# Moving one of two gate caps from VectorE to GpSimd in a two-layer gated linear attention kernel, with all hand-written engine orders rewritten

## The chip, the cores and the metric

The kernel runs on the 8 cores of one Trainium2 chip. Each core works on its own share and writes its own part of the output; no core waits for another. The metric is the time on the device, in microseconds, of the slowest core.

## What is computed

The input x is (4, 32, 128, 64) in float32. The block has two layers of one form: the first ("intra") runs along the last axis, the second ("inter") along the axis of 128. A layer normalises over the 32 channels, stacks two neighbouring positions into 64 features, runs gated linear attention with 4 heads of 32 on them, folds the result back by a transposed convolution of width 2 and adds its own input.

```python
def _gla(x, Wq, Wk, Wv, Wg1, Wg2, Wr, gn, Wo):
    q = x @ Wq * Dk ** (-0.5); k = x @ Wk; v = x @ Wv
    gk = jax.nn.log_sigmoid(x @ Wg1 @ Wg2) / 32.0
    ...                                   # chunks of 32 positions
    gc = jnp.cumsum(gk, axis=2)
    q_i = q * jnp.exp(gc); k_i = k * jnp.exp(-gc)
    ...                                   # masked scores, times v, and a carried state
    o = o / jnp.sqrt(jnp.mean(o * o, -1, keepdims=True) + EPS) * gn.reshape(H, Dv)
    r = x @ Wr
    o = o.reshape(N, L, H * Dv) * (r * jax.nn.sigmoid(r))
    return o @ Wo
```

The line with `jax.nn.sigmoid(r)` is the output gate. The line with `log_sigmoid` is the decay gate.

## The kernel before, in words

A core's work is cut into 16 groups of 512 tokens, 8 for each layer. The projections of layer 0 run in 16 half groups (kh 0 to 15, two to a group), those of layer 1 in 8 more (kh 16 to 23). Attention within a window is one masked product, so nothing is carried from group to group.

For each kh: TensorE projects the decay gate (`project_z`, lines 884 and 885) and v (`project_v`, 894 and 895). ScalarE takes the exponential (`gate_exp`, 445), VectorE caps it at 2^60 (`cap_gate`, 658), ScalarE takes the logarithm (`gate_log`, 465), VectorE forms the gate (`max_gate`, 665) and its 16-bit upper part (`split_gate_hi`, 672), and GpSimd the lower part (`split_gate_lo`, 387; for kh 0 and 16 it is VectorE, 679). TensorE sums both (`sum_gate`, 931 and 932), ScalarE exponentiates (`decay_exp_q`, `decay_exp_k`, 476 and 482), TensorE projects q and k (900, 901), VectorE multiplies (`decay_q` 696, `decay_k` 710).

For each group g: scores on TensorE (`scores0` 949, `scores_early` 986, `scores_late` 1005), a mask on VectorE (`mask_scores`, 721 and 728), attention on TensorE (`attend0` 967, `attend_early` 1025, `attend_late` 1043), its square on ScalarE (`square_o`, 513), the mean square on TensorE (1052), its logarithm on ScalarE (`log_ms`, 521). The output gate: `project_r` on TensorE, `exp_r` (488) and `copy_r` (494) on ScalarE, `cap_exp_r` on VectorE (736: the minimum with 2^60, from the tile er to the tile ecap), `sigmoid_log` on ScalarE (502, to rln). Then VectorE adds both logarithms (`factor_log`, 752), ScalarE exponentiates (`factor`, 532), VectorE has multiplied output by r (`out_r`, 743), and GpSimd multiplies the two (`gated_out`, 397). The heads (1069, 1079, 1107) and the stores to Y, ZA and ZB (776, 781, 786) end a piece of a layer. At the turn from layer 0 to layer 1, pieces 1 to 3 of Y are stored and normalised chunk by chunk: `mean_x` and `var_x` (852), `center` (635), `square_x` (415), `log_x` (419), `exp_x` (425), `norm_x` (644), `split_hi` (430), `split_lo` (650).

The order of the work is written out by hand as one list of calls for each engine (TensorE, VectorE, ScalarE, GpSimd and the SyncE queue, which issues all loads of the token tiles F, the spreads of q and the stores). Each call waits on semaphore counts, then issues. An engine runs its list in order, so a call that waits holds up all that follow it. `keep_clock(n, bank)` (848) is n products of `ones32` with itself, whose result nobody reads; in the trace one such dummy is two matrix records. The kernel before has 13 of them: 8 near 12.6 us, 3 before 25 us and 2 at the turn.

er and ecap are single tiles; rln has two. `exp_r(g)` waits until `cap_exp_r(g - 1)` is done, `cap_exp_r(g)` until `sigmoid_log(g - 1)` is done.

Of the kernel before, what the change touches and what calls it, by code (L numbers as in the profile page):

```python
# [16 lines left out]
ALU = mybir.AluOpType  # L17
# [42 lines left out]
DMA = 16  # L60
# [67 lines left out]
def build(nc, x, xres, const, layers, out):  # L128
    ctx = ExitStack()
    with ctx:  # L130
# [174 lines left out]
        def _(sp):  # L305
# [67 lines left out]
            load_group(9); load_group(10); load_group(11); load_group(12); load_group(13); load_group(14)  # L373
            load_group(15); store_late(0); store_early(); store_late(1); store_late(2); store_late(3)
# [3 lines left out]
        def _(pool):  # L378
# [20 lines left out]
            split_gate_lo(1); split_gate_lo(2); split_gate_lo(3); split_gate_lo(4); split_gate_lo(5); split_gate_lo(6)  # L399
            split_gate_lo(7); split_gate_lo(8); gated_out(0); split_gate_lo(9); split_gate_lo(10); gated_out(1)  # L400
            split_gate_lo(11); split_gate_lo(12); gated_out(2); split_gate_lo(13); gated_out(3); split_gate_lo(14)
            gated_out(4); split_gate_lo(15); gated_out(5); gated_out(6); split_gate_lo(17); split_gate_lo(18)
            split_gate_lo(19); split_gate_lo(20); gated_out(8); split_gate_lo(21); gated_out(9); split_gate_lo(22)
            gated_out(10); split_gate_lo(23); gated_out(11); gated_out(12); gated_out(13); gated_out(14)

        @block.scalar
        def _(act):
# [141 lines left out]
            square_x(2); gate_log(0); copy_v(0); log_x(2); gate_exp(1); exp_x(2); gate_log(1); copy_v(1); decay_exp_q(0)  # L549
            decay_exp_k(0); gate_exp(2); copy_v(2); gate_log(2); decay_exp_q(1); decay_exp_k(1); square_x(3)  # L550
            gate_exp(3); split_hi(2); gate_log(3); log_x(3); exp_x(3); decay_exp_q(2); gate_exp(4); decay_exp_k(2)
            gate_log(4); copy_v(3); exp_r(0); copy_r(0); gate_exp(5); decay_exp_q(3); copy_v(4); decay_exp_k(3)
            gate_log(5); split_hi(3); copy_v(5); decay_exp_q(4); gate_exp(6); decay_exp_k(4); gate_log(6)
            sigmoid_log(0); square_o(0); exp_r(1); copy_r(1); gate_exp(7); copy_v(6); decay_exp_q(5); gate_log(7)
            decay_exp_k(5); copy_v(7); sigmoid_log(1); gate_exp(8); decay_exp_q(6); decay_exp_k(6); gate_log(8)
            exp_r(2); copy_r(2); log_ms(0); gate_exp(9); copy_v(8); decay_exp_q(7); gate_log(9); decay_exp_k(7)
            square_o(1); decay_exp_q(8); decay_exp_k(8); gate_exp(10); factor(0); copy_v(9); gate_log(10); exp_r(3)
            copy_r(3); log_ms(1); gate_exp(11); decay_exp_q(9); copy_v(10); gate_log(11); decay_exp_k(9); square_o(2)
            factor(1); sigmoid_log(2); gate_exp(12); decay_exp_q(10); decay_exp_k(10); log_ms(2); copy_v(11)
            gate_log(12); exp_r(4); square_o(3); copy_r(4); gate_exp(13); decay_exp_q(11); sigmoid_log(3); gate_log(13)  # L560
# [7 lines left out]
            copy_shared(); gate_exp(17); factor(7); gate_log(17); copy_v(16); decay_exp_q(16); gate_exp(18)
            decay_exp_k(16); square_x(7); gate_log(18); decay_exp_q(17); log_x(7); decay_exp_k(17); copy_v(17); exp_r(8)
            copy_r(8); exp_x(7); gate_exp(19); decay_exp_q(18); decay_exp_k(18); gate_log(19); split_hi(7); exp_r(9)  # L570
            square_o(8); copy_hi(2); copy_r(9); sigmoid_log(8); copy_v(18); log_ms(8); gate_exp(20); gate_log(20)
            decay_exp_q(19); decay_exp_k(19); square_o(9); factor(8); exp_r(10); sigmoid_log(9); gate_exp(21)
            copy_r(10); log_ms(9); decay_exp_q(20); gate_log(21); decay_exp_k(20); factor(9); sigmoid_log(10)
            copy_v(19); exp_r(11); square_o(10); gate_exp(22); copy_r(11); copy_v(20); sigmoid_log(11); gate_log(22)
            log_ms(10); decay_exp_q(21); decay_exp_k(21); gate_exp(23); exp_r(12); copy_r(12); square_o(11); copy_v(21)
            decay_exp_q(22); decay_exp_k(22); gate_log(23); factor(10); copy_v(22); log_ms(11); exp_r(13); copy_r(13)
            square_o(12); sigmoid_log(12); sigmoid_log(13); factor(11); decay_exp_q(23); decay_exp_k(23); log_ms(12)
            keep_edges(); square_o(13); exp_r(14); factor(12); log_ms(13); sigmoid_log(14); copy_r(14); square_o(14)
            factor(13); copy_v(23); exp_r(15); copy_r(15); log_ms(14); sigmoid_log(15); square_o(15); factor(14)
# [3 lines left out]
        def _(dve):  # L583
# [212 lines left out]
            prepare_norm(0); center(0); center(1); copy_gate_weight(0, pC); norm_x(0); weights_hi(0); norm_x(1)  # L796
            split_lo(0); weights_lo(0); prepare_norm(1); copy_lo(0); split_lo(1); prepare_sums(0); center(2)
            cap_gate(0); copy_lo(1); prepare_head(0, pHead[0]); max_gate(0); copy_gate_weight(1, pO); split_gate_hi(0)
            prepare_sums(1); split_gate_lo(0); prepare_sums(2); cap_gate(1); prepare_head(1, pHead[1]); max_gate(1)
            split_gate_hi(1); decay_q(0); decay_k(0); cap_gate(2); center(3); max_gate(2); norm_x(2); weights_hi(1)  # L800
            split_gate_hi(2); cap_gate(3); decay_k(1); decay_q(1); max_gate(3); norm_x(3); split_gate_hi(3); cap_gate(4)
            decay_q(2); decay_k(2); max_gate(4); split_lo(2); cap_exp_r(0); split_gate_hi(4); cap_gate(5); decay_q(3)
            mask_scores(0, 0); max_gate(5); mask_scores(0, 1); decay_q(4); cap_gate(6); split_lo(3); split_gate_hi(5)
            max_gate(6); decay_k(3); out_r(0); cap_exp_r(1); split_gate_hi(6); cap_gate(7); mask_scores(1, 0)
            max_gate(7); decay_k(4); mask_scores(1, 1); cap_gate(8); decay_q(5); split_gate_hi(7); max_gate(8)
            decay_k(5); decay_q(6); cap_exp_r(2); split_gate_hi(8); cap_gate(9); decay_k(6); decay_q(7); max_gate(9)
            factor_log(0); decay_k(7); split_gate_hi(9); out_r(1); decay_q(8); cap_gate(10); mask_scores(2, 0)
# [25 lines left out]
        def _(pe):  # L833
# [399 lines left out]
```

## Time and profile before

| what | value |
|---|---|
| median of 3 runs | 177.53 us (176.22 to 178.15) |
| the profiled execution's own time | 177.58 us |
| its span on the slowest core (core 2) | 175.7 us |
| spans of the 8 cores in it | 171.2 to 175.7 us |
| TensorE busy | 153.9 us (88%) |
| VectorE busy | 146.1 us (83%) |
| ScalarE busy | 138.7 us (79%) |
| GpSimd busy | 47.7 us (27%) |

The span runs from a core's first to its last instruction; the time of the execution is 1.9 us more. In rows of the trace, PE is TensorE, PEld its weight loads, DVE VectorE, ACT ScalarE, POOL GpSimd. An instruction's duration holds its latency: neighbours on one engine overlap, and the distance of their starts is what each costs the engine.

### The profile page before, as it was taken

What the parts mean: (1) busy time and instruction counts of PE and PEld (TensorE: products, weight loads), DVE (VectorE), ACT (ScalarE), POOL (GpSimd) and SP (SyncE); (2) the same over time, 40 slices, a digit from 0 to 9 for tenths busy, and PEclk for the clock granted to TensorE, in tenths of its full rate; (3) what the DMA queues carried; (4) which work ended last, traced back from release to release, by engine and by line L of the source; (5) the groups of instructions that cost most, each with busy time, mean ns of one, the idle gap of its engine ahead of it and who ended that gap; (6) DMA issues with size and microseconds to landing.
All of it is one profiled execution on the core that took longest, in us unless ns stands there. A gap on an engine that the chain in (4) does not pass through costs nothing.

```text
span 175.7 us, 8118 instructions; the slowest of 8 cores (171.2 to 175.7 us)
## 1 busy us (share of the span) xinstructions
PE 153.9 (88%) x3410; PEld 108.5 (62%) x3410; DVE 146.1 (83%) x259; ACT 138.7 (79%) x267; POOL 47.7 (27%) x46
## 2 busy tenths in 40 slices
PE   1989888999899787999998688999999999998990
PEld 1557576776587655766655474766666776655750
DVE  5369898999999986999989739999799789886670
ACT  2289889999999786787896259999899979756850
POOL 6000024413235522255223000222142324213220
PEclk9999999999999999999999858999999999999998
DMA  6834541025454310202011221002121100000021
GB/s 136 215 130 135 95 83 46 11 63 91 75 94 80 68 28 9 60 0 52 17 28 43 39 48 29 6 7 40 16 32 20 18 4 4 6 6 4 4 81 46
DMA packets 27429, 8.64 MB, mean 49 GB/s; under 512 B 24512, under 2 KB 25504, under 8 KB 27392
## 3 DMA queue, kind: packets, MB, share of 16 engines
q1 hardware_dynamic: 26800, 7.41, 20.4%
q8 instruction: 27, 0.44, 1.1%
q10 hardware_dynamic: 416, 0.35, 0.8%
q0 software_dynamic: 176, 0.35, 0.7%
q14 instruction: 10, 0.08, 0.2%
HBM read 2.63 MB, written 0.52 MB: 18 GB/s over the span
## 4 chain that ended last, share of the span: by engine, by line
PE 65%; ACT 14%; issue 11%; DVE 6%; DMA 2%; ACTq 0%; DVEq 0%
PE pAO L1052 6%; PE pAO L967 5%; PE pAO L949 4%; PE pQK L900 4%; PE pAO L1005 4%; PE pGV L884 4%; PE pQK L901 4%; PE pC L931 3%; PE pGV L894 3%; PE pGV L885 3%; PE pAO L1043 2%; PE pGV L895 2%; PE pAO L986 2%; PE pC L932 2%; PE pAO L1025 2%
## 5 line engine op out<-in xcount | busy, mean ns | idle before, releaser
L387 POOL TENSOR_TENSOR gate_lo<-gate,gate_hi 128x512 f16<-128x512 f32 x22 | 26.7, 1214 | 83.2 <-DVE gate_hi L672 81.2
L397 POOL TENSOR_TENSOR og<-o_r,fac 128x512 f32<-128x512 f32 x14 | 18.4, 1314 | 37.0 <-ACT fac L532 21.2
L721 DVE TENSOR_TENSOR AT<-pAO,CONST 128x1024 f32<-128x1024 f32 x16 | 19.2, 1214 | 0.0
L445 ACT ACTIVATE gexp<-pGV 128x512 f32<-128x512 f32 x24 | 14.3, 598 | 5.9 <-PE pGV L885 5.5
L900 PE MATMUL pQK<-F,Whi 128*128 128x512 f16 (+1 forms) x48 | 16.6, 346 | 1.0 <-DVE QI L696 0.9
L665 DVE SCALAR_TENSOR_TENSOR gate<-pGV,gln 128x512 f32<-128x512 f32 x24 | 16.4, 685 | 1.0 <-ACT gln L465 0.8
L728 DVE TENSOR_TENSOR AT<-pAO,CONST 128x1024 f32<-128x1024 f32 x12 | 14.6, 1220 | 3.1 <-PE pAO L1005 3.1
L884 PE MATMUL pGV<-Whi,F 128*128 128x128 f16 x96 | 13.9, 223 | 3.1 <-DVE gate L665 1.2
L901 PE MATMUL pQK<-F,Wlo 128*128 128x512 f16 (+1 forms) x48 | 16.4, 344 | 0.0
L465 ACT ACTIVATE gln<-gcap 128x512 f32<-128x512 f32 x24 | 15.1, 631 | 0.7 <-DVE gcap L658 0.5
L885 PE MATMUL pGV<-Wlo,F 128*128 128x128 f16 x96 | 13.9, 223 | 1.5 <-issue 1.5
L895 PE MATMUL pGV<-Wlo,F 128*128 128x128 f16 x96 | 13.7, 223 | 0.8 <-issue 0.8
L482 ACT ACTIVATE ek<-pC 128x512 f32<-128x512 f32 x24 | 14.3, 598 | 0.0
L658 DVE TENSOR_SCALAR gcap<-gexp 128x512 f32<-128x512 f32 x24 | 10.5, 438 | 4.6 <-ACT gexp L445 4.3
L884 PEld LDWEIGHTS pGV<-Whi,F 128*128 128x128 f16 x96 | 9.3, 99 | 8.2 <-issue 5.9
L894 PE MATMUL pGV<-Whi,F 128*128 128x128 f16 x96 | 13.9, 223 | 0.4 <-ACT v L459 0.3
L931 PE MATMUL pC<-tri,gate_hi 128*128 128x128 f16 x96 | 13.3, 219 | 0.7 <-POOL gate_lo L387 0.3
L513 ACT ACTIVATE osq<-pAO 128x512 f32<-128x512 f32 x16 | 9.6, 602 | 4.7 <-PE pAO L1043 2.4
L932 PE MATMUL pC<-tri,gate_lo 128*128 128x128 f16 x96 | 13.3, 219 | 0.0
L1052 PE MATMUL pAO<-osq,ones 128*128 128x512 f32 x24 | 13.1, 627 | 0.0
L752 DVE SCALAR_TENSOR_TENSOR fac_ln<-rln,msln 128x512 f32<-128x512 f32 x14 | 10.0, 715 | 3.3 <-ACT msln L521 3.2
L696 DVE TENSOR_TENSOR QI<-pQK,eq 128x256 f32<-128x256 f32 (+1 forms) x24 | 12.1, 506 | 0.7 <-PE pQK L901 0.3
(161 smaller groups left out, 411.1 us busy)
## 6 DMA issues: line engine op xcount, KB each, us to landing
Qbd<-QI SPq DMA_DIRECT2D x28, 64.0 KB, 2.0
X<-in_x SPq DMA_DIRECT2D x4, 260.0 KB, 6.3
F<-U0hi SPq DMA_DIRECT2D x14, 64.0 KB, 2.4
F<-U0lo SPq DMA_DIRECT2D x14, 64.0 KB, 2.5
XRES<-in_xres SPq DMA_DIRECT2D x1, 512.0 KB, 3.9
F<-U SPq DMA_DIRECT2D x16, 32.0 KB, 2.0
F<-UL SPq DMA_DIRECT2D x12, 32.0 KB, 2.5
CONST<-in_const SPq DMA_DIRECT2D x1, 336.0 KB, 7.9
```

The costliest lines, as they stand in the source:

```text
L387: nc.gpsimd.tensor_tensor(gate_lo[kh % 2][:], gate[kh % 2][:], gate_hi[kh % 2][:], ALU.subtract).then_inc(gate_lo_ready, 1)
L397: nc.gpsimd.tensor_tensor(og[:, g % PG, :], o_r[g % 2][:], fac[:], ALU.mult).then_inc(og_ready, 1)
L721: nc.vector.tensor_tensor(to[:].rearrange("p (a w q) -> p a w q", w=2, q=OWN), pA[:, x, :].rearrange("p (a q) -> p a q", q=OWN).unsqueeze( ...
L884: nc.tensor.matmul(pGV[:, 0, j], tok, Whi[n][:, 0, :], start=True, stop=False)
L885: last = nc.tensor.matmul(pGV[:, 0, j], tok, Wlo[n][:, 0, :], start=False, stop=True)
L894: nc.tensor.matmul(pGV[:, 1, j], tok, Whi[n][:, 1, :], start=True, stop=False)
L895: last = nc.tensor.matmul(pGV[:, 1, j], tok, Wlo[n][:, 1, :], start=False, stop=True)
L900: nc.tensor.matmul(to, Whi[n][:, m, :], moving, start=True, stop=False)
L901: return nc.tensor.matmul(to, Wlo[n][:, m, :], moving, start=False, stop=True)
L931: nc.tensor.matmul(o, gate_hi[kh % 2][:, j, :], tri[n][:], start=True, stop=False)
L932: last = nc.tensor.matmul(o, gate_lo[kh % 2][:, j, :], tri[n][:], start=False, stop=True)
L1052: nc.tensor.matmul(p_ms(g), ones32[:], osq[:], start=True, stop=True).then_inc(ms_done, 1)
```

## The change

`cap_exp_r` leaves VectorE's list and enters GpSimd's, 16 calls. It becomes one instruction with two operations (minimum with 2^60, maximum with 0; er is an exponential, so the maximum alters nothing). Its waits are the same. All five lists are in a new order, by a planner whose cost for any 256 TensorE records has a higher floor. There are 20 dummies in place of 13. SyncE loses one wait.

```diff
@@ sync
-            load_group(5); spread_q(2)
-            sp.wait_ge(k_done, 6)
-            load_group(6); spread_q(3); load_group(7); spread_q(4); spread_q(5); spread_q(6); spread_q(7); load_group(8)
+            load_group(5); spread_q(2); load_group(6); spread_q(3); load_group(7); spread_q(4); spread_q(5); spread_q(6)
...
-            load_group(15); store_late(0); store_early(); store_late(1); store_late(2); store_late(3)
+            load_group(14); load_group(15); store_early(); store_late(0); store_late(1); store_late(2); store_late(3)
@@ gpsimd
+            def cap_exp_r(g):
+                pool.wait_ge(er_ready, g + 1)
+                if g > 0:
+                    pool.wait_ge(rln_ready, g)
+                nc.gpsimd.tensor_scalar(ecap[:], er[:], EXP_CAP, 0.0, ALU.min, ALU.max).then_inc(ecap_ready, 1)
...
+            split_gate_lo(1); split_gate_lo(2); split_gate_lo(3); cap_exp_r(0); split_gate_lo(4); split_gate_lo(5)
+            split_gate_lo(6); cap_exp_r(1); split_gate_lo(7); split_gate_lo(8); cap_exp_r(2); gated_out(0)
+            split_gate_lo(9); split_gate_lo(10); cap_exp_r(3); split_gate_lo(11); gated_out(1); split_gate_lo(12)
+            cap_exp_r(4); gated_out(2); split_gate_lo(13); split_gate_lo(14); cap_exp_r(5); gated_out(3)
+            split_gate_lo(15); gated_out(4); cap_exp_r(6); gated_out(5); cap_exp_r(7); gated_out(6); split_gate_lo(17)
...
+            gated_out(11); cap_exp_r(12); split_gate_lo(23); gated_out(12); cap_exp_r(13); cap_exp_r(14); cap_exp_r(15)
+            gated_out(13); gated_out(14)
@@ scalar, at the turn
-            log_ms(6); split_hi(4); sigmoid_log(7); factor(6); last_sigmoid(7); square_x(5); square_x(6); log_x(5)
-            log_x(6); gate_exp(16); exp_x(5); exp_x(6); square_o(7); gate_log(16); split_hi(5); split_hi(6); log_ms(7)
+            log_ms(6); sigmoid_log(7); split_hi(4); factor(6); last_sigmoid(7); square_x(5); log_x(5); copy_shared()
+            exp_x(5); square_x(6); log_x(6); exp_x(6); gate_exp(16); split_hi(5); gate_log(16); square_o(7); copy_v(16)
@@ vector
-            def cap_exp_r(g):
-                dve.wait_ge(er_ready, g + 1)
-                if g > 0:
-                    dve.wait_ge(rln_ready, g)
-                nc.vector.tensor_scalar(ecap[:], er[:], EXP_CAP, None, ALU.min).then_inc(ecap_ready, 1)
...
-            factor_log(6); split_lo(4); store(1); weights_lo(1); mask_scores(7, 0); center(5); store(2); center(6)
-            mask_scores(7, 1); cap_gate(16); norm_x(5); norm_x(6); out_r(7); max_gate(16); split_gate_hi(16)
+            factor_log(5); decay_q(15); out_r(6); decay_k(15); norm_x(4); factor_log(6); store(1); split_lo(4)
+            weights_lo(1); center(5); mask_scores(7, 0); store(2); center(6); norm_x(5); mask_scores(7, 1); cap_gate(16)
+            norm_x(6); split_lo(5); max_gate(16); out_r(7); split_gate_hi(16); last_silu(7); split_gate_lo(16)
@@ tensor, at the start, at the turn and at the end
-            mean_x(3); project_z(2); project_v(2); keep_clock(1, pA[:, 0]); sum_gate(1, 0); project_k(1)
+            mean_x(3); sum_gate(0, 0); project_k(0)
+            pe.wait_ge(f_loaded[1], 4 * DMA)
+            project_v(2); project_q(0); project_z(2); var_x(3); sum_gate(1, 0); project_q(1); project_v(3); project_k(1)
...
-            head0(1); scores0(7, 0); scores0(7, 1)
+            head0(1); scores0(7, 0)
             pe.wait_ge(y_ready, 2)
-            mean_x(5); head0(2)
+            mean_x(5); scores0(7, 1); keep_clock(1, pO); head0(2); var_x(5)
             pe.wait_ge(y_ready, 3)
-            keep_clock(2, pO); mean_x(6); var_x(5); var_x(6)
+            mean_x(6); keep_clock(2, pA[:, 0]); var_x(6)
             pe.wait_ge(xln_ready, 7)
-            project_z(16); attend0(7, 0); attend0(7, 1); project_v(16); mean_square(7); project_k(16); project_z(17)
+            keep_clock(1, pA[:, 0]); project_z(16); project_k(16); attend0(7, 0); attend0(7, 1); project_v(16)
...
-            project_r(15, 24); mean_square(14); attend_late(15); residual_late(5); head_late(5); mean_square(15)
+            project_r(15, 24); project_v(23); keep_clock(3, pQ); scores_late(15, 1); mean_square(14)
+            pe.wait_ge(v_ready, 2 * DMA)
+            residual_late(5); attend_late(15); head_late(5); mean_square(15); residual_late(6)
```

## Rows read from the trace of the kernel before

**Rows 1.** The page: span, then each engine's busy time

```profile
span 175.7 us, 8118 instructions; the slowest of 8 cores (171.2 to 175.7 us)
PE 153.9 (88%) x3410; PEld 108.5 (62%) x3410; DVE 146.1 (83%) x259; ACT 138.7 (79%) x267; POOL 47.7 (27%) x46
```

**Rows 2.** Span and mean granted clock of some cores

```profile
core 1: 174.8 us, clock 0.986
core 2: 175.7 us, clock 0.978
...
core 4: 171.2 us, clock 0.998
core 5: 174.5 us, clock 0.994
```

**Rows 3.** Busy time by stage, core 2

```profile
core 2: us, PE busy (x) PEld busy (x) DVE busy (x) ACT busy (x) POOL busy (x), PEclk, DMA share, GB/s
20.00:65.00 45.00, 40.83 (x879) 31.02 (x876) 43.09 (x80) 41.44 (x83) 16.31 (x13) 1.00 0.36 66
65.00:97.00 32.00, 29.72 (x638) 20.21 (x632) 29.43 (x48) 25.32 (x50) 11.17 (x9) 1.00 0.13 29
97.00:113.00 16.00, 12.90 (x175) 9.07 (x166) 11.35 (x23) 10.25 (x23) 1.16 (x1) 0.79 0.19 32
113.00:164.00 51.00, 49.10 (x1429) 33.25 (x1427) 43.10 (x70) 44.00 (x85) 15.08 (x12) 1.00 0.08 14
```

**Rows 4.** Chain that ended last, by engine

```profile
PE 65%; ACT 14%; issue 11%; DVE 6%; DMA 2%; ACTq 0%; DVEq 0%
```

**Rows 5.** Costliest groups: busy, mean ns, idle before and its releaser

```profile
L736 DVE TENSOR_SCALAR ecap<-er 128x512 f32<-128x512 f32 x16 | 6.7, 421 | 0.0
L387 POOL TENSOR_TENSOR gate_lo<-gate,gate_hi 128x512 f16<-128x512 f32 x22 | 26.7, 1214 | 83.2 <-DVE gate_hi L672 81.2
L397 POOL TENSOR_TENSOR og<-o_r,fac 128x512 f32<-128x512 f32 x14 | 18.4, 1314 | 37.0 <-ACT fac L532 21.2
```

**Rows 6.** VectorE in order of time, 40.3 to 41.3 us: start, duration

```profile
40.34 0.41 DVE L736 TENSOR_SCALAR ecap<-er 128x512 f32<-128x512 f32 x1
40.67 0.42 DVE L672 CAST gate_hi<-gate 128x512 f16<-128x512 f32 x1
41.01 0.42 DVE L658 TENSOR_SCALAR gcap<-gexp 128x512 f32<-128x512 f32 x1
```

**Rows 7.** A VectorE instruction beside one of GpSimd, near 63 us

```profile
62.65 1.16 POOL L387 TENSOR_TENSOR gate_lo<-gate,gate_hi 128x512 f16<-128x512 f32 x1 [2.16 <-DVE gate_hi L672]
63.26 1.10 DVE L752 SCALAR_TENSOR_TENSOR fac_ln<-rln,msln 128x512 f32<-128x512 f32 x1 [0.69 <-ACT msln L521]
L752 DVE SCALAR_TENSOR_TENSOR fac_ln<-rln,msln x14: 674/688/1097, 50.1 to 165.9; 128x512 f32<-128x512 f32 x14
```

**Rows 8.** TensorE at the turn, 98.9 to 108.7 us

```profile
98.90 0.71 PE L848 MATMUL pAO<-ones 128*128 128x128 f32 x4 [1.59 <-DVE Y L776]
99.45 0.52 PE L852 MATMUL pGV<-Y,ones 128*128 128x128 f32 x2
...
102.92 1.94 PE L967 MATMUL pAO<-AT,v 128*32 128x64 f32 x64
...
108.60 0.22 PE L931 MATMUL pC<-tri,gate_hi 128*128 128x128 f16 x1 [0.21 <-issue]
```

**Rows 9.** VectorE at the turn, 98.4 to 109 us

```profile
98.42 0.43 DVE L776 SCALAR_TENSOR_TENSOR Y<-pQK,cols,XRES 128x128 f32<-128x128 f32 x1
...
105.55 0.69 DVE L743 TENSOR_TENSOR o_r<-pAO,r_raw 128x512 f32<-128x512 f32 x1 [0.81 <-ACT osq L513]
106.16 0.68 DVE L665 SCALAR_TENSOR_TENSOR gate<-pGV,gln 128x512 f32<-128x512 f32 x1
```

**Rows 10.** 99 to 107 us, core 5, then core 2

```profile
99.00:107.00 8.00, 6.42 (x104) 4.17 (x104) 5.44 (x12) 5.48 (x14) 0.00 (x0) 1.00 0.28 47
99.00:107.00 8.00, 7.54 (x93) 5.52 (x94) 3.92 (x8) 4.06 (x10) 0.00 (x0) 0.57 0.25 42
```

**Rows 11.** The two VectorE instructions of rows 9 on core 5

```profile
99.18 0.43 DVE L776 SCALAR_TENSOR_TENSOR Y<-pQK,cols,XRES 128x128 f32<-128x128 f32 x1
104.62 0.69 DVE L743 TENSOR_TENSOR o_r<-pAO,r_raw 128x512 f32<-128x512 f32 x1
```

**Rows 12.** A pair of dummies before 25 us

```profile
24.29 0.61 PE L848 MATMUL pAO<-ones 128*128 128x128 f32 x4
```

**Rows 13.** TensorE in order of time, `mean_x(3)`

```profile
20.62 0.60 PE L853 MATMUL pAO<-X,ones 128*128 128x260 f32 x2
21.06 0.60 PE L854 MATMUL pAO<-X,ones 128*128 128x260 f32 x2
```

More of the change, by code:

```diff
@@ L568, in _ @@
[L568 to L572, printed above, removed]
@@ L815, in _ @@
-            mask_scores(6, 1); factor_log(5); cap_exp_r(7); decay_q(15); decay_k(14); out_r(6); norm_x(4); decay_k(15)
-            factor_log(6); split_lo(4); store(1); weights_lo(1); mask_scores(7, 0); center(5); store(2); center(6)
-            mask_scores(7, 1); cap_gate(16); norm_x(5); norm_x(6); out_r(7); max_gate(16); split_gate_hi(16)
-            last_silu(7); split_gate_lo(16); cap_gate(17); last_out(7); max_gate(17); split_gate_hi(17); store(3)
-            decay_q(16); center(7); cap_gate(18); decay_k(16); split_lo(5); max_gate(18); split_gate_hi(18); decay_q(17)
@@ L830, in _ @@
-            store(5); out_r(15); last_silu(15); last_out(15); store(6); store(7); store(8)
+            center(0); prepare_norm(0); center(1); copy_gate_weight(0, pC); norm_x(0); weights_hi(0); norm_x(1)
+            split_lo(0); weights_lo(0); copy_lo(0); split_lo(1); prepare_sums(0); center(2); prepare_sums(1)
+            cap_gate(0); copy_lo(1); copy_gate_weight(1, pO); max_gate(0); prepare_head(0, pHead[0])
+            prepare_head(1, pHead[1]); split_gate_hi(0); split_gate_lo(0); cap_gate(1); center(3); max_gate(1)
@@ new lines, in _ @@
+            cap_gate(13); decay_k(9); decay_q(10); split_gate_hi(12); max_gate(13); decay_q(11); decay_k(10); out_r(3)
+            mask_scores(4, 0); mask_scores(4, 1); cap_gate(14); split_gate_hi(13); decay_k(11); max_gate(14)
+            decay_q(12); factor_log(3); split_gate_hi(14); out_r(4); mask_scores(5, 0); decay_k(12); decay_q(13)
+            mask_scores(5, 1); cap_gate(15); factor_log(4); max_gate(15); split_gate_hi(15); decay_q(14); decay_k(13)
+            weights_hi(1); store(0); decay_k(14); out_r(5); mask_scores(6, 0); mask_scores(6, 1); center(4)
@@ L832, in _ @@
+            mask_scores(12, 1); factor_log(11); mask_scores(13, 0); out_r(12); mask_scores(13, 1); decay_k(22)
+            cap_gate(23); decay_q(22); max_gate(23); factor_log(12); split_gate_hi(23); mask_scores(14, 0); out_r(13)
+            mask_scores(14, 1); store(4); decay_q(23); decay_k(23); out_r(14); mask_scores(15, 0); factor_log(13)
+            mask_scores(15, 1); factor_log(14); store(5); out_r(15); last_silu(15); last_out(15); store(6); store(7)
+            store(8)
         @block.tensor
@@ L1121, in _ @@
             pe.wait_ge(e_ready[1], 1)
+            pe.wait_ge(xln_ready, 3)
             pe.wait_ge(x_in[3], DMA)
[L1123 to L1127 removed]
@@ new lines, in _ @@
+            project_z(3); project_q(2); keep_clock(2, pA[:, 0]); sum_gate(2, 0); project_k(2); project_z(4)
+            scores0(0, 0); project_r(0, 3); keep_clock(1, pO); scores0(0, 1); project_v(4); project_q(3); project_z(5)
+            sum_gate(3, 1); keep_clock(1, pO); project_q(4); project_v(5); project_k(3); project_z(6); sum_gate(4, 1)
+            attend0(0, 0); project_r(1, 5); attend0(0, 1); project_z(7); scores0(1, 0); project_k(4); project_v(6)
+            sum_gate(5, 2); project_q(5); scores0(1, 1); project_z(8); sum_gate(6, 2); project_k(5); project_q(6)
@@ new lines, in _ @@
+            project_v(7); project_r(2, 7); mean_square(0); project_z(9); sum_gate(7, 3); project_k(6); attend0(1, 0)
+            scores0(2, 0); project_q(7); sum_gate(8, 3); scores0(2, 1); project_z(10); attend0(1, 1); project_k(7)
+            project_r(3, 9); project_q(8); project_v(8); mean_square(1); project_z(11); sum_gate(9, 4); project_v(9)
+            project_q(9); project_k(8); attend0(2, 0); attend0(2, 1); scores0(3, 0); project_z(12); sum_gate(10, 4)
+            scores0(3, 1); project_v(10); mean_square(2); project_r(4, 11); project_v(11); project_q(10); project_z(13)
@@ new lines, in _ @@
+            project_k(9); sum_gate(11, 5); attend0(3, 0); attend0(3, 1); scores0(4, 0); project_q(11); project_k(10)
+            project_v(12); scores0(4, 1); sum_gate(12, 5); project_z(14); mean_square(3); project_q(12); project_k(11)
+            project_r(5, 13); project_v(13); attend0(4, 0); attend0(4, 1); scores0(5, 0); scores0(5, 1); sum_gate(13, 6)
+            project_k(12); project_v(14); mean_square(4); project_q(13); sum_gate(14, 6); project_z(15); project_k(13)
+            project_q(14); project_r(6, 15); attend0(5, 0); head0(0); attend0(5, 1); project_k(14)
@@ L1142, in _ @@
             pe.wait_ge(y_ready, 1)
-            mean_x(4); project_r(6, 15); project_q(14); scores0(6, 0); scores0(6, 1); sum_gate(15, 7); project_k(14)
-            mean_square(5); project_r(7, 16); var_x(4); project_q(15); attend0(6, 0); attend0(6, 1); project_v(15)
-            project_k(15); mean_square(6)
+            scores0(6, 0); scores0(6, 1); sum_gate(15, 7); mean_square(5); mean_x(4); project_r(7, 16); project_q(15)
+            attend0(6, 0); attend0(6, 1); var_x(4); project_v(15); project_k(15)
@@ L1164, in _ @@
[L1164 to L1168 removed]
+            mean_x(7); project_q(17); sum_gate(17, 8); scores_early(8); project_k(17); var_x(7); project_r(8, 18)
```

166 lines of the change are left out of this document (69 added, 97 removed).

## The prediction, made before the result was known

> **What bounds the kernel now.** Read the page's first lines first [rows 1]: TensorE is busy 88% of the span, VectorE 83%, ScalarE 79%, GpSimd 27%. Three engines are close together, so the average over the span decides nothing. Then read the spans of the cores [rows 2]: the same program takes 171.2 us on core 4 and 175.7 us on core 2, and the slowest one is the time. Then the busy time by stage [rows 3]. From 20 to 65 us VectorE has 43.1 of 45 us (96%), ScalarE 41.4, TensorE 40.8: VectorE comes first there and little separates the three. From 65 to 97 us TensorE and VectorE stand level (29.7 and 29.4 of 32). From 97 to 113 us, the turn from layer 0 to layer 1, nobody is full and the granted clock averages 0.79. From 113 to 164 us TensorE has 49.1 of 51 us (96%), VectorE only 43.1. The chain that ended last agrees [rows 4]: TensorE holds 65% of it, VectorE 6%, and 11% is "issue", time in which nothing visible was waited for. So work taken from VectorE can pay in layer 0 alone, and in layer 1 only fewer or better placed TensorE records could.
>
> **The change part by part.** All sums are made against the profiled execution: 177.6 us, which is its span of 175.7 and 1.9 us around it. The median of the three runs is 177.5, so the two can be taken as one.
>
> The caps leave VectorE. 16 instructions of 421 ns [rows 5]. Their durations overlap with their neighbours': the cap starts at 40.34, the next instruction at 40.67, the one after at 41.01 [rows 6], so one costs VectorE 0.33 us and all 16 cost 5.3. The eight of layer 1 lie where TensorE is full, and I count nothing for them: TensorE's 49.1 of 51 us is their cover. The eight of layer 0 give 8 x 0.33 = 2.6 us. That is the most they can bring. What is late next is ScalarE from 20 to 65 us (VectorE minus four caps is 41.8, ScalarE 41.4) and TensorE from 65 to 97 (29.7, VectorE then 28.1). The least is nothing. I take half, -1.3 us, as VectorE is ahead of the others by about what goes.
>
> The caps arrive on GpSimd. No row shows a one-input instruction of this size there. From below it is bounded by VectorE's 0.42 us, from above by GpSimd's two-input instruction of the same size, 1.31 us [rows 5]; I take 0.9, nearer to the same engine. 16 x 0.9 = 14 us on an engine that is busy 47.7 of 175.7 us: busy time is no question there. Its queue is: behind a cap stands a `split_gate_lo` or a `gated_out`, and `sum_gate` on TensorE waits for the first. GpSimd idles 83.2 us ahead of its 22 `split_gate_lo` [rows 5], 3.8 us each, so a cap that has its input in time fits. I count 0 for it and keep the other case as a rival. `sigmoid_log`, which takes the cap's output, stands at least three ScalarE calls behind its `exp_r` in most places of the new list, 1.5 us or more, against 0.9; where it does not (`sigmoid_log(15)` at the end) ScalarE may wait some 0.5 us.
>
> GpSimd and VectorE get in each other's way. `factor_log` at 63.26 us lasts 1.10 us where the median is 0.69, beside a `split_gate_lo` that runs until 63.81 [rows 7]: 0.41 us lost. This is rare now: the mean of the 14 is 0.715 against the median of 0.688, 0.4 us in all over the 45 us that GpSimd computes. 14 us more of it give +0.1; since casts and caps may be met too I take +0.2. The Trainium skill ("SBUF — State Buffer", section "Who interferes with whom") has a harder rule for this: GpSimd and a VectorE instruction with two SBUF inputs or in a 2-port mode exclude each other for a whole instruction. By rows 7 this trace agrees for two inputs. By that rule each cap on GpSimd can stop one VectorE instruction, which is the second rival below.
>
> The turn, order. After Y is stored TensorE runs two dummies before `mean_x(6)`: they start at 98.90, the means at 99.45 [rows 8]. The new list has the means first and two dummies behind them, in the time that `center(6)` and `square_x(6)` need anyway: -0.55. One dummy and `project_k(16)` now stand ahead of `attend0(7)`: +0.2 and +0.4 for it. Then `out_r(7)`, which starts at 105.55, has `max_gate(16)` behind it, 106.16, ahead of the split [rows 9]; the new list makes that gate first, while `attend0(7)` still runs, and takes 0.6 off the way to `sum_gate(16)`, which starts at 108.60 [rows 8]. Together -0.55; I take -0.5. The bounds are -1.2 (none of the additions is on the path) and +0.6 (all are, and the early gate gains nothing).
>
> The turn, clock. On core 2 the granted clock from 99 to 107 us is 0.57, on core 5 it is 1.00 [rows 10]; of the two levels core 2 spent most of this at 1.2 GHz, the other was at 2.4. Ahead of the fall TensorE on core 2 had idled 1.59 us waiting for Y [rows 8]. From the store to `out_r(7)` core 2 takes 105.55 - 98.42 = 7.13 us [rows 9], core 5 104.62 - 99.18 = 5.44 [rows 11]. So the low clock cost core 2 1.7 us; without it core 2 would have ended at 174.0 and the slowest span would be core 5's 174.5 [rows 2] (core 1, if its lower mean clock were spared, below its 174.8). That is worth 1.2 us of the time. The new list puts a dummy, `scores0(7, 1)` and `var_x(5)` into the wait before Y, and three dummies behind it, so TensorE is less idle before the place where the clock fell. I take the whole -1.2; the least is 0.
>
> The dummies. Two of them last 0.61 us before 25 us [rows 12], 0.3 each. Seven more cost 2.1 us if all stand on the path, nothing if all fall into waits. Those at the turn are counted above. The four before 45 us and the three before `scores_late(15, 1)`, which waits for a mask, I take at +0.3.
>
> The start. `mean_x(3)` goes ahead of `sum_gate(0)`, which takes 21.06 + 0.60 - 20.62 = 1.0 us with its latency, some 0.9 for TensorE [rows 13], and makes that sum as much later, and `var_x(3)` comes earlier in return. Bounds -0.5 and +0.9; I take +0.2.
>
> SyncE. The wait on `k_done` before `load_group(6)` goes. `load_group(6)` still waits for `project_r(2)`, far later than the half group 6 of k, so it is worth nothing. The order of the first two stores matters little, since three stores of the last pieces follow them: 0. The end of TensorE's list keeps its chain (mask, attention, square, mean square, factor, head): 0, within 0.4 either way.
>
> The sum: -1.3 + 0.2 - 0.5 - 1.2 + 0.3 + 0.2 = -2.3 us. 177.6 - 2.3 = 175.3 us.
>
> **The rivals.** First, VectorE's relief is taken up by its neighbours. ScalarE has 92% of 20 to 65 us [rows 3] and 14% of the chain against VectorE's 6% [rows 4]; then the 1.3 us are gone, and if the low clock returns on one of eight cores half of the 1.2 too. 177.6 - 0.5 - 0.6 + 0.5 = 177.0 us.
>
> Second, exclusion: each of the eight caps of layer 0 stops a VectorE instruction as in rows 7, 8 x 0.41 = 3.3 us, which is more than the 2.6 that leave. The term of -1.3 turns into about +0.7, less the +0.2 counted: 177.6 - 0.5 - 1.2 + 0.7 + 0.5 = 177.1 us. For it: rows 7. Against it: 45 us of GpSimd work cost `factor_log` 0.4 us in all so far.
>
> Third, on the other side: GpSimd's list in order. A cap waits there for er, or is just running, when `gate_hi` comes; `split_gate_lo` behind it is late by up to 0.9 us, and with it `sum_gate`, the exponentials, q and k. In the new list a cap stands directly ahead of a `split_gate_lo`, or one call further, at kh 4, 7, 9, 11, 13, 15, 19, 20, 21 and 23, ten places. From three such delays on the path the gain of 2.3 is gone; with five it is 177.6 - 2.3 + 5 x 0.9 = 179.8 us. For it: er is made from a projection that itself waits for the sums of later half groups. Against it: the 3.8 us of idle time ahead of each.
>
> Fourth, TensorE's records spread better. 11% of the chain is "issue" [rows 4], and the eight cores spread over 4.5 us with one program [rows 2]. If the slowest core came near to core 4's 171.2, the time would be about 173.1, and with half of the layer 0 term 172.5 us. Nothing in the rows says that the new order does this.
>
> **How the numbers follow.** The forecast has 0.48, the first rival 0.20, exclusion 0.12, the GpSimd list 0.12, the spread records 0.08. The predicted time is 175.3 us; the forecast's own range is 174.0 to 176.6, from half of the clock and VectorE terms either way. The range that should hold it 8 times in 10 goes from 173.3, short of the fourth rival, to 178.3, over the first two. Changes under 1% (1.8 us) can hardly be told from none, so faster begins at 175.8. Three quarters of the forecast lie there (0.36), the fourth rival (0.08) and a part of the first two (0.06): 0.50. Slower by over 1% is the third and a tail of the others: 0.14. The rest is 0.36.
>
> **What would show it.** VectorE's busy time falls by about 6.7 us and GpSimd's rises by 14; from 20 to 65 us VectorE is no longer the fullest engine. `Y` to `out_r(7)` takes under 5.4 us on the slowest core, at a granted clock of 1.00. The first store of Y, at which layer 0 can be timed, comes about 1 us earlier. Wrong would be: a cap over 1.3 us on GpSimd; idle time of TensorE ahead of `sum_gate` put down to `gate_lo`; `factor_log` and the casts visibly longer in the mean; the low clock at the turn again; or TensorE's busy time from 113 to 164 us stretched by more than a microsecond.

## The result, and the profile after

| | before | after |
|---|---|---|
| median (runs) | 177.33 us (4) | 182.79 us (4; 181.38 to 184.20) |
| ratio to before | | 1.029, interval 1.021 to 1.036 |
| profiled execution | 177.58 us | 181.38 us |

The kernel became 2.9% slower where 175.3 us was predicted, and its time lies above the stated range of 173.3 to 178.3 us as well. In some executions cores show a lower granted clock and the time is some per cent longer; the ratios leave those executions out, the medians hold all. Here are the page's first lines, the chain, and the spans of five cores after the change.

```profile
span 179.6 us, 8149 instructions; the slowest of 8 cores (176.4 to 179.6 us)
PE 157.8 (88%) x3424; PEld 110.6 (62%) x3424; DVE 142.7 (79%) x243; ACT 138.5 (77%) x267; POOL 57.2 (32%) x62
PE 58%; DVE 12%; issue 10%; ACT 10%; SPq 5%; DMA 3%; POOL 0%; DVEq 0%; ACTq 0%; POOLq 0%
```

```profile
core 0: 179.4 us, clock 0.993
...
core 2: 176.8 us, clock 0.995
...
core 4: 179.3 us, clock 0.977
...
core 6: 179.6 us, clock 0.975
core 7: 176.4 us, clock 0.990
```

VectorE fell by 3.4 us and GpSimd rose by 9.5 against [rows 1]. Even the fastest core, 176.4, is slower than the slowest core of before [rows 2]: this is a loss on every core. Busy time by stage, core 6:

```profile
20.00:65.00 45.00, 40.88 (x800) 30.93 (x798) 42.63 (x75) 41.20 (x83) 18.76 (x17) 1.00 0.37 68
65.00:97.00 32.00, 30.84 (x706) 20.99 (x704) 29.37 (x46) 25.78 (x52) 13.67 (x13) 1.00 0.12 28
97.00:113.00 16.00, 13.77 (x265) 9.73 (x266) 12.56 (x26) 12.61 (x27) 1.16 (x1) 1.00 0.20 36
113.00:164.00 51.00, 46.93 (x1218) 30.56 (x1214) 37.95 (x58) 38.48 (x75) 17.07 (x17) 0.93 0.09 15
```

Read it against [rows 3]. Up to 113 us nothing accounts for a loss, and the clock at the turn is whole. From 113 to 164 us TensorE did 1218 products against 1429, and VectorE and ScalarE did less too (58 and 75 instructions against 70 and 85); only GpSimd, which has the caps now, did more. So time the same events in both kernels (start on VectorE, median of the eight cores, us):

| | o_r(6) | o_r(8) | o_r(10) | o_r(12) | last q (QI) | last AT | last ZB |
|---|---|---|---|---|---|---|---|
| before | 91.6 | 119.5 | 134.4 | 149.9 | 156.6 | 162.6 | 170.0 |
| after | 90.8 | 118.0 | 131.9 | 146.4 | 160.1 | 166.7 | 174.6 |

Up to o_r(12) the changed kernel is 3.5 us ahead, at the end 4.6 behind. Now TensorE in the last stage, core 2 (start, duration; in brackets the idle time before):

```profile
148.03 1.10 PE L1043 MATMUL pAO<-AT,v 128*32 128x64 f32 x64
149.06 0.61 PE L1005 MATMUL pAO<-QI,KX 32*64 32x64 f32 x25
151.19 0.81 PE L1005 MATMUL pAO<-QI,KX 32*64 32x64 f32 x39 [1.51 <-issue]
...
158.75 1.04 PE L1005 MATMUL pAO<-QI,KX 32*64 32x64 f32 x55
161.62 0.38 PE L1005 MATMUL pAO<-QI,KX 32*64 32x64 f32 x9 [1.83 <-issue]
...
168.08 1.12 PE L1052 MATMUL pQK<-osq,ones 128*128 128x512 f32 x2 [0.32 <-ACT osq L520]
172.07 0.24 PE L1102 MATMUL pQK<-ogE,E 128*32 128x2 f32 x8 [0.77 <-DVE og L767]
```

Both large gaps stand inside one call (25 of 64 score products, then 39; and 55, then 9). A call of `scores_late` waits once, ahead of its first product, so they are no wait for data: "issue". The first is there on all eight cores (1.51 to 2.06 us), the second (1.67 to 1.83) on the three whose clock did not fall. On the other five the clock falls right behind the first, as on core 6:

```profile
150.88 0.62 PE L1005 MATMUL pAO<-QI,KX 32*64 32x64 f32 x25
153.55 1.34 PE L1005 MATMUL pAO<-QI,KX 32*64 32x64 f32 x39 [2.06 <-issue]
154.82 3.56 PE L1079 MATMUL pGV<-og,E 128*32 128x504 f32 x16
```

And the same core's busy times from 152 to 159 us, with the granted clock as the third value from the end:

```profile
152.00:159.00 7.00, 5.45 (x62) 2.43 (x62) 1.97 (x3) 2.15 (x5) 1.50 (x2) 0.60 0.01 4
```

The granted clock is 0.60 in this stretch, so most of it was at the 1.2 GHz level.

### The profile page after: what moved, and what is told of

It is laid out like the page before. It is cut to its first block, busy times and chain, and to the rows that moved or that the text cites. A ratio compares the mean times of both kernels' runs of the same rounds, so it can differ in the third digit from the quotient of the medians.

```text
span 179.6 us, 8149 instructions; the slowest of 8 cores (176.4 to 179.6 us)
## 1 busy us (share of the span) xinstructions
PE 157.8 (88%) x3424; PEld 110.6 (62%) x3424; DVE 142.7 (79%) x243; ACT 138.5 (77%) x267; POOL 57.2 (32%) x62
## 4 chain that ended last, share of the span: by engine, by line
PE 58%; DVE 12%; issue 10%; ACT 10%; SPq 5%; DMA 3%; POOL 0%; DVEq 0%; ACTq 0%; POOLq 0%
PE pAO L1052 6%; PE pAO L1005 4%; PE pAO L949 4%; PE pAO L967 4%; PE pQK L900 3%; SPq L334 3%; PE pQK L901 3%; PE pC L931 2%; PE pAO L1025 2%; PE pGV L884 2%; DVE xn L651 2%; PE pGV L894 2%; PE pC L900 2%; PE pGV L1079 2%; DVE gate L672 2%
## 5 line engine op out<-in xcount | busy, mean ns | idle before, releaser
L728 DVE TENSOR_TENSOR AT<-pAO,CONST 128x1024 f32<-128x1024 f32 x16 | 19.3, 1216 | 1.3 <-PE pAO L949 1.3
L483 ACT ACTIVATE eq<-pC 128x256 f32<-128x256 f32 (+1 forms) x24 | 11.0, 458 | 8.8 <-PE pC L932 8.7
L884 PE MATMUL pGV<-Whi,F 128*128 128x128 f16 x96 | 13.3, 219 | 1.7 <-DVE gate L672 1.0
L744 DVE TENSOR_TENSOR o_r<-pAO,r_raw 128x512 f32<-128x512 f32 x16 | 10.9, 682 | 4.3 <-ACT osq L520 4.3
L392 POOL TENSOR_SCALAR ecap<-er 128x512 f32<-128x512 f32 x16 | 9.8, 614 | 11.1 <-ACT rln L509 9.9
L894 PE MATMUL pGV<-Whi,F 128*128 128x128 f16 x96 | 13.3, 220 | 0.0
L895 PE MATMUL pGV<-Wlo,F 128*128 128x128 f16 x96 | 13.3, 219 | 0.0
L885 PE MATMUL pGV<-Wlo,F 128*128 128x128 f16 x96 | 13.3, 219 | 0.0
L949 PE MATMUL pAO<-Qbd,ki 64*64 64x64 f32 x512 | 11.0, 224 | 1.9 <-DMA Qbd<-QI 0.7
```

The source lines that it names most:

```text
L728: nc.vector.tensor_tensor(to[:].rearrange("p (a w q) -> p a w q", w=2, q=OWN), pA[:, x, :].rearrange("p (a q) -> p a q", q=OWN).unsqueeze( ...
L884: nc.tensor.matmul(pGV[:, 0, j], tok, Whi[n][:, 0, :], start=True, stop=False)
L894: nc.tensor.matmul(pGV[:, 1, j], tok, Whi[n][:, 1, :], start=True, stop=False)
L949: a = nc.tensor.matmul(pA[line % 2 * WIN:(line % 2 + 1) * WIN, pair, at:at + 2 * OWN], ki[kh % NK][r, line * WIN:(line + 1) * WIN], Qbd[g ...
```

## The experiments

Ratios are to the kernel before as it ran beside each, with their 95% intervals. Where a kernel is cut from two, every engine runs one kernel's list up to a call, and then the other's list without what has been done.

**The caps alone.** e1 has the lists of before, with the 16 caps in GpSimd's list at about their old times; e2 the new lists, with the caps on VectorE.

```diff
 # e1, gpsimd
-            split_gate_lo(3); split_gate_lo(4); split_gate_lo(5)
+            split_gate_lo(3); cap_exp_r(0); split_gate_lo(4); split_gate_lo(5); cap_exp_r(1)
 # e2, vector
-            split_gate_hi(5); split_gate_hi(6); decay_q(4); out_r(0); cap_gate(7); decay_k(4); max_gate(7); decay_q(5)
+            split_gate_hi(5); split_gate_hi(6); decay_q(4); out_r(0); cap_gate(7); decay_k(4); max_gate(7); cap_exp_r(1)
+            decay_q(5)
```

> The kernel before in its own orders, with the 16 output gate caps on GpSimd where its list has room. Theory A (the loss is made at the end of the new lists, not by the caps): the time stays at that of before or a little under it, 176.0 to 178.0 us. Theory B (the caps on GpSimd hold up the lower gate parts behind them, or block VectorE): slower than before, 180 us or more.

> The changed kernel with its caps back on VectorE, at the times at which GpSimd ran them. Theory A: still slow, 182 to 185 us, as the end is the same. Theory B: the loss goes, 177 to 179 us.

e1: 177.72 us beside 177.70, 1.000 (0.996 to 1.005). e2: 186.33, 1.048 (1.044 to 1.053). In the old lists the move is worth nothing, within 0.8 us. In the new ones it is worth 3.5 us (1.048 against 1.029), with the caps of e2 at GpSimd's times and not at places made for VectorE. So the caps on GpSimd do not make the loss; it is in the lists. e1's groups:

```profile
L387 POOL TENSOR_TENSOR gate_lo<-gate,gate_hi 128x512 f16<-128x512 f32 x22 | 26.5, 1204 | 73.8 <-DVE gate_hi L682 73.8
L394 POOL TENSOR_SCALAR ecap<-er 128x512 f32<-128x512 f32 x16 | 10.8, 673 | 12.3 <-ACT er L497 9.4
```

GpSimd still idles 3.4 us ahead of each `split_gate_lo`.

**Which half.** e5 has the old lists up to `attend_early(8)` (TensorE) and the new ones behind it; e6 the reverse. The other engines are cut at `copy_hi(2)`, `copy_lo(2)` and `split_gate_lo(18)`.

> Lists in the order of before until the turn is over (TensorE to attend_early(8)), from there the new order; caps on GpSimd. If the loss is made in layer 1 alone, it is as slow as the changed kernel or slower by the lead that the new layer 0 gave: 182.5 to 184.5 us. If layer 0 and the turn take part, 178 to 181 us.

> The new order until the turn is over, from there the order of before; caps on GpSimd. If the loss is made in layer 1 alone, the lead of layer 0 is left: 175.5 to 177.5 us. If layer 0 and the turn take part, 179 us or more.

e5: 188.18, 1.049 (1.043 to 1.053). e6: 181.33, 1.022 (1.017 to 1.028). The new second half alone brings the loss. It brings more than the whole, but how much more is not told: at its cut `mean_square` waits 1.99 us for `out_r` (122 to 125 us, all cores). e6 was not clean either: at the cut `project_r(9)` stood ahead of `project_k(18)` and waited for an exponential, on all cores (core 6 here):

```profile
118.12 0.10 PEld L902 LDWEIGHTS pC<-F,Whi 128*128 128x128 f16 x1 [1.55 <-ACT ek L490]
118.13 0.39 PE L902 MATMUL pC<-F,Whi 128*128 128x512 f16 x1 [1.38 <-ACT ek L490]
```

The cores on which the low clock followed took 176.2 to 178.6 us, the two without it 174.6 and 175.7.

**Where in the second half.** e4 cuts at `scores_late(12, 1)`, e10 at `scores_early(11)`, e9 at `project_r(9, 19)`; the other engines at the calls of the same time. New lists first, old ones from there.

```diff
 # e10, tensor
-            project_q(20); sum_gate(21, 12); project_z(22); mean_square(10); scores_late(12, 0); attend_early(11)
+            project_q(20); project_z(22); project_v(20); project_q(21); scores_late(12, 0); mean_square(10)
```

> The changed kernel up to half group 22, from there all lists in the order of before, with the caps on GpSimd. Theory A: the end is restored and the lead of 2 to 3 us that the new lists have at out_r(12) is kept, 174.5 to 176.5 us. Theory B: the caps stay where they were in layer 0, so the time stays over 180 us.

> The new orders up to the two-sided sum of half group 20 and the tenth head (scores of head 11), from there the old orders on every engine, with the caps of the exponential still on GpSimd. Unlike the cut at half group 22, it lies ahead of everything in which the two orders of the end differ (when half group 23 gets its gate, when its q and k stand), and the two lists have the same calls behind them on TensorE, so it should bring no wait of its own. If the loss lies in the order of the end (q of half group 23 at 160.1 us after the change against 156.6 before), the last q returns to about 155.5 to 157, the stretch from there to the last output returns to about 13.5, and the time is 176 to 178.5: the loss of 5 us is gone and perhaps 1 us of the lead kept. If the loss lies in the new orders as a whole (their 20 dummies, the earlier layer), the time stays above 181.

> The same with the cut one half group earlier, behind the r projection of head 9: the new orders for the first layer and the turn alone, the old ones for the second layer. The earlier cut of this kind had a wait of TensorE of 1.38 us at 118 us for the exponential ek, because the r projection of head 9 stood ahead of the k projection of half group 18; here it stands behind it, so that wait is gone and with it the low clock of 6.8 us that followed on most cores. If the order of the end is the loss, 175.5 to 178; if the low clock at 118 was not caused by that wait, it stays and the time is 180 to 182.

e4: 183.34, 1.030 (1.024 to 1.036); its cut made a wait of 2.94 us for a mask at 145 us on every core, and a low clock beside it, so it told nothing. e10: 177.69 beside 177.74, 1.002 (0.998 to 1.006). e9: 177.65, 1.001 (0.997 to 1.006). This is the decisive pair: all 5 us lie behind the cut of e10, that is, after 131 us. In e10 the events are o_r(10) 131.0, o_r(12) 149.1, last q 156.1, last AT 161.9, last ZB 169.6. So the lead of 3.5 us at o_r(12) was no time saved, only work put off. On core 2 of each, TensorE is still busy for 22.6 us from o_r(12) on in the changed kernel, 19.3 in the one before and 19.5 in e10 (dummies left out). What stands behind that event now and stood ahead of it: the rest of `scores_late(13, 1)`, v and q of 22, `project_r(13)`, `sum_gate(23)` and `project_q(23)`. TensorE at e10's end, core 2:

```profile
151.01 1.02 PE L1054 MATMUL pAO<-osq,ones 128*128 128x512 f32 x2
151.98 1.16 PE L1007 MATMUL pAO<-QI,KX 32*64 32x64 f32 x64
...
158.55 0.98 PE L1045 MATMUL pAO<-AT,v 128*32 128x64 f32 x55
159.95 0.33 PE L1045 MATMUL pAO<-AT,v 128*32 128x64 f32 x9 [0.41 <-issue]
160.76 1.16 PE L1007 MATMUL pAO<-QI,KX 32*64 32x64 f32 x64
```

(Core 0 of this execution had a low clock at 35 us and spans 177.8 us; the others span 172.6 to 175.7.) From 145 us to its last product core 2 waits 0.6 us in all, the changed kernel's core 2 4.6 (0.16 + 1.51 + 1.83 + 0.32 + 0.77). Neither has a low clock before 170 us, and their spans are 173.7 and 176.8.

**The dummies.** e7 drops eight: five single ones before 108 us and the three ahead of `scores_late(15, 1)`.

```diff
-            project_r(15, 24); project_v(23); keep_clock(3, pQ); scores_late(15, 1); mean_square(14)
+            project_r(15, 24); project_v(23); scores_late(15, 1); mean_square(14)
```

> The changed kernel with 8 of its 20 dummies taken out (left: 8 at the start and two pairs). If the added dummies cost what they last, 8 x 0.2 to 0.3 us, the time falls by 1.5 to 2.3 us to 180.5 to 181.3; if they fill waits, it stays within 0.7 us of 182.8, or rises where the clock then falls.

183.51, 1.039 (1.032 to 1.046): no gain without them. TensorE's idle time over the span grew by 2.0 us (median of the cores, 24.0 against 22.0), as its busy time fell by 1.8.

**The late last q.** e8 makes the gate of half group 23 early (`cap_gate(23)` behind `decay_k(21)` and so on), e11 its q and k too.

```diff
 # e11, tensor
-            attend_late(13); scores_late(14, 0); head_early(4); sum_gate(23, 14); scores_late(14, 1); project_q(23)
+            attend_late(13); sum_gate(23, 14); project_q(23); scores_late(14, 0); project_k(23); head_early(4)
```

> The changed kernel with the decay gate of half group 23 (cap, logarithm, maximum, split) ahead of the masks of group 13, as before, copy_r(13) ahead of square_o(13), and sum_gate(23) ahead of scores_late(14, 0). Theory A2 (the late gate of half group 23 strings the end out): 179 to 181 us, with gcap of 23 some 7 us behind that of 22 in place of 14. Rival A1 (the gap inside the score products and the low clock alone): 182 us or more.

> The changed kernel with one chain of its end put earlier on all engines and nothing else: the gate of half group 23 (cap, log, product, both halves) and its q and k. On TensorE its cumulative sum and its q projection stand ahead of scores_late(14, 0), its k projection right behind it; on ScalarE its two decay exponentials stand behind sigmoid_log(12); on VectorE decay_q(23) and decay_k(23) follow out_r(13) and mask_scores(14, 1). Theory, the last q is what is late (160.1 us against 156.6 before, with the same 13 to 14.5 us behind it): decay_q(23) moves to 156 to 157.5 and the time to 178 to 179.5. Rival, the end as a whole is limited by what TensorE still has to do there (its instructions arrive late inside the scores, its clock falls after it, and dummies stand in it): the last q moves forward but the last output does not follow it, the stretch from q to the end grows to 17 us or more, and the time stays at 181 to 183.5.

e8: 183.21, 1.032 (1.025 to 1.038); a wait of 1.41 us of `attend_late(13)` for ScalarE came with it, since `exp_r(13)` had been put ahead of `log_ms(12)`. e11 leaves that out, and puts `decay_q(23)` and `decay_k(23)` as early. e11: 182.46, 1.025 (1.019 to 1.032). In e11 the last q moved from 160.1 to 155.3 us, earlier than before the change, and the last ZB from 174.6 to 173.7 only; from q to the end it is 18.4 us instead of 14.5. 1.025 and 1.029 can't be told apart. The theory of the late q fell.

**The gaps.** If 64 short products in 1.1 us outrun the supply of instructions, long products between such calls should help. e3 and e12 part them, e13 is e11 with its v projection moved as in e12.

```diff
 # e3
-            attend_late(13); scores_late(14, 0); head_early(4)
+            attend_late(13); head_early(4); scores_late(14, 0)
 # e12, on top of e3
-            attend_late(14); scores_late(15, 0); project_r(15, 24); project_v(23)
+            attend_late(14); project_v(23); scores_late(15, 0); project_r(15, 24)
```

> The changed kernel with head_early(4) moved from behind scores_late(14, 0) to ahead of it, one call on TensorE. Theory A1 (TensorE runs out of instructions in the middle of scores_late(14, 0), as 64 short products use up a block of 256 records faster than the next arrives): with 1.9 us of long products ahead of the place the gap there falls from 1.5 to 2.1 us to under 0.7, the low clock behind it is rarer, and the time falls from 182.8 to 180 to 181.5 us. Rival A2 (only the late gate of half group 23 counts): the gap is filled but the end stays, 182.5 us or more.

> The changed kernel, on TensorE only two calls moved: head_early(4) ahead of scores_late(14, 0), so that these 64 short products no longer follow the 64 of attend_late(13), and the v projection of half group 23 (16 products of 128 columns) ahead of scores_late(15, 0), so that these no longer follow the 64 of attend_late(14). The state of every other list stays. Theory, TensorE runs out of instructions in runs of short products, because a block of them is asked for too late for 64 products in 1.4 us: both gaps (1.51 and 1.83 us on core 2, at 151 and 162 us) shrink below 0.7 us each, the low clock behind the first is gone, and the time falls by 2 to 3.5 us to 179.5 to 181. The move of head_early(4) alone removed the first gap and lengthened the second. Rival, the gaps hide waits for data that would come anyway: gaps named after AT, KX or gate take their place and the time stays at 182 to 184.

> The kernel with the last q and k early (182.5 us against 178.4 of before), and the v projection of half group 23 ahead of scores_late(15, 0) as well. In that kernel the last q stood 4.8 us earlier and the end followed by 0.9 us only; TensorE waited 0.70, 0.44 and 1.47 us at 152, 159 and 162 us. Theory of the late instructions: the gap of 1.2 to 1.5 us at 162 is gone, and the time falls by 1.2 to 2 us, to 180.5 to 181.5 beside 178.4. Rival: another wait (for the copy of v or for AT) takes its place, and the time stays.

e3: 183.52, 1.034 (1.027 to 1.042). e12: 183.38, 1.027 (1.019 to 1.035). e13: 183.71, 1.023 (1.013 to 1.033). None can be told from the 1.029 of the changed kernel. e12, core 3:

```profile
146.25 0.57 PE L1007 MATMUL pAO<-QI,X 32*64 32x64 f32 x23 [0.73 <-issue]
...
154.91 1.16 PE L1007 MATMUL pAO<-QI,KX 32*64 32x64 f32 x64 [0.79 <-DVE AT L737]
...
161.96 0.50 PE L1007 MATMUL pAO<-QI,KX 32*64 32x64 f32 x17 [1.12 <-issue]
168.54 1.13 PE L1054 MATMUL pQK<-osq,ones 128*128 128x512 f32 x2 [0.64 <-ACT osq L521]
```

In e12 the first gap, in the scores of group 14, is gone; the 0.73 us here stand in those of group 13, where the changed kernel has at most 0.46. The second is shorter (1.08 to 1.38 us) but is there on all eight cores, and the low clock follows it on four. A wait of 0.79 us for a mask is new, and one of 0.32 for a square became 0.64. Both theories were half right, and neither repaired the end.

## Why the prediction was wrong

- **The step that failed** is "The end of TensorE's list keeps its chain: 0, within 0.4 either way". It measured +4.8 us, some 1.5 either way: the ratio is 1.029 after and 1.002 with the old lists behind half group 20 (e10). I had compared the chain of calls and not what stands between them. The new list runs `attend_late(13)` ahead of `scores_late(14, 0)`, and `sum_gate(23)`, q and k of 23 behind the first scores of group 14. Where no clock falls (core 2 of the changed kernel and of e10) 2.8 us are waits of TensorE (14.9 against 12.2 us in all behind its first product), 0.8 are the three last dummies, and 0.8 are longer scores (L1005, 10.1 us, against 9.3 in e10). These are more than the 3.1 us by which the two spans differ, as the changed kernel's first product starts 0.7 us earlier, among other things. On five cores the low clock comes on top: on core 6 `head_early` takes 3.56 us instead of 1.86.
- **The caps leave VectorE**, -1.3 us: in the old lists it measured 0.0 (e1). Core 2 of e1 from 20 to 65 us:

```profile
20.00:65.00 45.00, 40.83 (x861) 31.02 (x861) 42.45 (x77) 41.37 (x83) 18.89 (x17) 1.00 0.36 67
```

  VectorE is at 42.5 us where it had 43.1 [rows 3], TensorE and ScalarE stand where they stood. That the neighbours took the relief, the first rival, fits this; no run shows it apart. With the new lists the caps are worth 3.5 us (e2), 1.2 of them by o_r(6), so in layer 0 (92.1 us against 90.8), and the rest in layer 1 (last q 163.2 against 160.1). The other half of my argument, that in layer 1 the caps cannot matter because TensorE is full, thus held for the lists of before only.
- **The caps arrive on GpSimd**: 614 ns each, against my 0.9 us and bounds of 0.42 and 1.31. The page's group, and then the durations (shortest, median, longest) of `factor_log` on the same core:

```profile
L392 POOL TENSOR_SCALAR ecap<-er 128x512 f32<-128x512 f32 x16 | 9.8, 614 | 11.1 <-ACT rln L509 9.9
```

```profile
L753 DVE SCALAR_TENSOR_TENSOR fac_ln<-rln,msln x14: 678/683/693, 50.4 to 171.0; 128x512 f32<-128x512 f32 x14
```

  The Trainium skill ("GPSIMD Engine Reference", section "Elementwise — side-by-side cycle accounting") has 769 ns for 512 elements in its best loop; the row has 614 and decides. The third rival, GpSimd's queue, finds no support in e1: no time lost with the same 16 caps in order.
- **Exclusion**, the second rival, does occur, at a smaller price than its 3.3 us. In e1 caps and VectorE instructions stretch each other (core 2: a cap, the cast beside it, another cap, the `factor_log` beside it, then the durations of all 24 casts):

```profile
32.51 0.93 POOL L394 TENSOR_SCALAR ecap<-er 128x512 f32<-128x512 f32 x1 [0.71 <-ACT er L497]
32.89 0.83 DVE L682 CAST gate_hi<-gate 128x512 f16<-128x512 f32 x1
...
141.19 0.90 POOL L394 TENSOR_SCALAR ecap<-er 128x512 f32<-128x512 f32 x1
141.53 1.10 DVE L756 SCALAR_TENSOR_TENSOR fac_ln<-rln,msln 128x512 f32<-128x512 f32 x1
L682 DVE CAST gate_hi<-gate x24: 417/421/830, 19.0 to 146.8; 128x512 f16<-128x512 f32 x24
```

  Five VectorE instructions beside a cap are longer than their median there, by 1.3 us together, 0.7 of it in layer 0. It fits that VectorE's busy time fell by 4.0 us (146.1 to 142.1), where 16 times 0.33 are 5.3. In the changed kernel only one such instruction is longer, a cast by 0.12 us, and the longest `factor_log` is 693 ns, where [rows 7] had 1097. Instructions beside GpSimd's long ones are still held: on core 2 an o_silu takes 1.33 us at 169.55, beside an og at 169.06.
- **The turn, clock**: the window of [rows 10] on the slowest core now reads

```profile
99.00:107.00 8.00, 6.76 (x112) 4.68 (x113) 5.91 (x13) 6.25 (x15) 0.00 (x0) 1.00 0.27 45
```

  and no core of after, e9 or e10 has the low clock at the turn in its profiled execution, where three cores of before did. But e1, which runs the old lists on TensorE, does not have it there either, so the cure is not shown. Nor did the term reach the time: in e9 and e10 single cores have a low clock at 18, 35 or 36 us instead, and their slowest core is at 175.8 and 175.7 us in the mean of the runs, before's at 175.4. Which core meets it, and where, differs from run to run; to take the whole 1.2 us from one execution's slowest core was the mistake.
- **The turn, order, and the dummies**: Y to out_r(7) is 98.75 to 104.71 on core 6, 5.96 us; I had said under 5.4. The first store of Y, which I had said would come 1 us earlier, starts at 83.6 us against 81.8 (median of the cores). In e10 TensorE's waits are 1.1 us shorter than before in the median and its busy time 1.3 us longer, mostly four more dummies: these filled waits. No run shows the terms of the turn's order, the dummies and the start one by one.
- **The sum** for everything but the end was -2.3 us; e10, which is all of it but the end, gives +0.4 by its ratio (-0.4 to +1.1). The errors of the smaller terms lie in this difference of 2.7 us; the +4.8 of the end decided the sign.

Open is what makes the gaps. The queue whose packets the trace calls "instruction" moves 27 packets of 16 KB in each kernel, for some 6850 TensorE records. In the changed kernel, core 2, 419 records (products and weight loads) run between the packets that start at 142.8 and 149.0 us and 371 between those at 152.6 and 159.2, and products resume 2.16 and 2.38 us after the late ones; in core 2 of e10 no two packets behind 130 us are more than 297 records apart, and the longest such gap is 0.41 us. In every kernel with the new end each core has an "issue" gap of 0.76 to 2.06 us behind 131 us, in those with the old end the longest is 0.97. That a late packet makes the gap fits this, but what would make it late was not found, and no run moved the packets alone. The number of records does not settle it either: 339 run between two packets of e10's layer 0, at 32.6 and 41.3 us on core 2, without a gap. Nor is the gap new. The kernel before has it in layer 0, in the middle of a `project_z`, here on core 2:

```profile
65.21 0.22 PE L884 MATMUL pGV<-Whi,F 128*128 128x128 f16 x1
66.95 0.22 PE L885 MATMUL pGV<-Wlo,F 128*128 128x128 f16 x1 [1.52 <-issue]
```

It reaches 0.70 to 1.52 us there on its eight cores; in layer 0 of the changed kernel the longest is 0.88. So the new lists have less of it where VectorE is the fullest engine, and more where TensorE is. The Trainium skill ("Runtime: NRT & Kernel Launch", section "Instruction fetch mechanics") says that instructions come in blocks of 16 KiB, 256 of them, and that the fetch is mostly hidden. The trace agrees on the size of a block. If the gaps are the fetch, it was not hidden in this end.

## What to carry to other kernels

An order that reaches an event in the middle earlier has saved nothing unless the work left is the same: compare what each engine still has to do at that point, before counting a lead. When all lists are rewritten with a small change, cut the two sets together at a place where both have done the same calls, and move the cut; look for a wait at the cut itself before reading the result (e4, e6). Where a bottleneck engine has slack somewhere, removing one of its waits is worth something only if nothing else is due behind it: six repairs of this end (e3, e7, e8, e11, e12, e13), each of a few calls, gave 1.023 to 1.039 where the changed kernel has 1.029; the old order gave 1.002.

## What the runs showed of the hardware that was not expected

TensorE can stand still for 1.5 to 2.1 us in the middle of 64 small products whose operands are all there, and on five cores of eight the granted clock then went to its lower level; 1.52 us of it occurred among 128x128 products too. A VectorE cast of 0.42 us took 0.83 beside a GpSimd cap of 0.93. A GpSimd instruction with one input and two operations takes 0.61 us for 128x512 in float32, half of its two-input form (1.21 and 1.29 us).
